# Windowed attention on eight cores: values and sums moved behind the scores, V projected by heads, projections last in the tick

### Which function is being tuned?

```python
def _L0_conv_ref(vid, modulator, w_qkv, b_qkv, w_proj, b_proj):
    # PS = 8, NUM_HEADS = 4, hd = 16, scale = hd ** -0.5
    x = vid.reshape(t, nh, PS, nw, PS, c)
    x = x.transpose(0, 1, 3, 2, 4, 5).reshape(t * nh * nw, PS * PS, c)
    x = x + modulator[None]
    qkv = jnp.einsum('bnc,dc->bnd', x, w_qkv) + b_qkv
    q, k, v = jnp.split(qkv, 3, axis=-1)
    q = q.reshape(B, N, NUM_HEADS, hd).transpose(0, 2, 1, 3) * scale
    k = k.reshape(B, N, NUM_HEADS, hd).transpose(0, 2, 1, 3)
    v = v.reshape(B, N, NUM_HEADS, hd).transpose(0, 2, 1, 3)
    attn = jnp.einsum('bhnd,bhmd->bhnm', q, k)
    attn = jax.nn.softmax(attn, axis=-1)
    out = jnp.einsum('bhnm,bhmd->bhnd', attn, v)
    out = out.transpose(0, 2, 1, 3).reshape(B, N, c)
    out = jnp.einsum('bnc,dc->bnd', out, w_proj) + b_proj
...
x = x + _L0_conv_ref(_gn(x), ...)     # _gn: group norm, 32 groups
x = x + _L1_conv_ref(_gn(x), W_real, W_imag)
```

### What does the change do?

TensorE's tick becomes: scores, (width transform), values and sums, first half of the transposes, second half, output projection, V, Q/K. The first half of the transposes gets a PSUM bank of its own, the one that V used; V moves into the two projection banks. V is projected by pairs of heads: 16 small matmuls (64 rows by 64 tokens stationary, 32 columns moving) in place of 2 (128 by 128 stationary, 128 moving), so that each partition half holds what its half of `v_diag` needs, and 2 ScalarE instructions copy it instead of 4. The output projection is cut likewise: 8 matmuls of 64 x 64 with 64 columns moving in place of 2 of 128 x 128 with 128 moving; the zero blocks of the block-diagonal weights are no longer multiplied. Each bank of the projections now takes the results of one partition half of the inputs. The width transform's modes go into the last score bank. ScalarE and GpSimd move and mask Q/K one tick later, VectorE normalises one chunk earlier, behind both subtractions, and the semaphores for transposes and exponentials are kept apart by half.

```diff
--- before.py
+++ after.py
...
-            v_diag = sb(early, "v_diag", [P, NC, CH * 2, 2, 2, HD])
+            v_diag = sb(early, "v_diag", [P, NC, 2, CH, 2, 2, HD])
...
-        w_v = sb("w_v", [P, P])
+        w_v = sb("w_v", [P, C])
...
-        qk_banks, score_banks = bank("qk_banks", 2), bank("score_banks", 4)
-        value_bank, v_bank = bank("value_bank"), bank("v_bank")
+        proj_banks, score_banks = bank("proj_banks", 2), bank("score_banks", 4)
+        value_bank, turn_bank = bank("value_bank"), bank("turn_bank")
+        qk_out, v_out, heads_out = (proj_banks[:].rearrange("p (b n) -> p b n", b=2)[:, :, lo:hi]
+                                    for lo, hi in ((0, 2 * P), (2 * P, 3 * P), (3 * P, 4 * P)))
+        v_out = v_out.rearrange("p b (a m) -> p b a m", a=CH)
+        modes_out = score_banks[:, 3 * 512 + 2 * P:3 * 512 + 3 * P]
...
+        turn_ps = [sem(f"turn_ps{u}") for u in range(UN)]
+        probs_ok = [sem(f"probs_ok{u}") for u in range(UN)]
...
-            def project_qk(s, c):
-                if not live(s, -1, c):
-                    return
-
-                wait_item(pe, xt_sum, s, -1, NG, c // 2 + 1)
-                wait_item(pe, qk_ok, s, -1, NC, c)
-                tok = xt[:, (s - 1) % XT, CH * c:CH * (c + 1), :]
-                for i in range(2):
-                    for odd in range(2):
-                        for ab in range(2):
-                            rows, to = slice(64 * ab, 64 * ab + 64), 64 * (ab ^ odd)
-                            o = 512 * odd + P * i
-                            last = nc.tensor.matmul(qk_banks[to:to + 64, o:o + P], w_qk[rows, i, 64 * ab:64 * ab + 64],
-                                                    tok[rows, odd::2, :], start=True, stop=True)
-                last.then_inc(qk_ps, 1)
-
-            def project_v(s, c):
-                if not live(s, -1, c):
-                    return
-
-                wait_item(pe, xt_sum, s, -1, NG, c // 2 + 1)
-                wait_item(pe, vd_ok, s, -1, NC, c)
-                for q in range(2):
-                    tok = xt[:, (s - 1) % XT, CH * c + 2 * q:CH * c + 2 * q + 2].rearrange("p w n -> p (w n)")
-                    last = nc.tensor.matmul(v_bank[:, (2 + q) * P:(3 + q) * P], tok, w_v[:], start=True, stop=True)
-                last.then_inc(v_ps, 1)
-
             def scores(s, t):
                 if not live(s, -1, t):
                     return
 
                 wait_item(pe, kh_ok, s, -1, NC, t + 1)
+                wait_item(pe, shift_ok, s, -1, 2 * NC, 2 * t)
...
-                wait_item(pe, shift_ok, s, -1, 2 * NC, 2 * t)
-                wait_item(pe, probs_ok, s, -1, NU, UN * (t - 1))
                 for twin in range(UP):
-                    for odd in range(2):
+                    for ab in range(2):
                         for half in range(2):
                             for g in range(2):
                                 rows = slice(64 * half + 32 * g, 64 * half + 32 * g + 32)
-                                to, o = 64 * (half ^ odd), 512 * (2 * half + g) + P * twin
+                                to, o = 64 * ab, 512 * (2 * half + g) + P * twin
                                 last = nc.tensor.matmul(score_banks[to:to + 64, o:o + P],
-                                                        qk_sb[rows, t % 4, odd, 0, twin, :],
-                                                        k_heads[rows, t % 4, odd, twin].rearrange("p h n -> p (h n)"),
+                                                        qk_sb[rows, t % 4, ab, 0, twin, :],
+                                                        k_heads[rows, t % 4, ab, twin].rearrange("p h n -> p (h n)"),
                                                         start=True, stop=True)
...
+            def width_transform(s, half):
...
+                if not live(s, -1, 4 * half):
+                    pe.wait_ge(shift_ok, 2 * NC * S)
...
+                            last = nc.tensor.matmul(modes_out[o:o + 32, :], fwd_w[:, eo, a, :], folded[:, eo, rows, a, :],
...
-                wait_item(pe, probs_ok, s, -1, NU, UN * t + UN)
+                wait_item(pe, heads_ok, s, -1, NC, t)
+                for u in range(UN):
+                    wait_item(pe, probs_ok[u], s, -1, NC, t + 1)
                 wait_item(pe, vd_ok, s, -1, NC, t + 1)
-                wait_item(pe, heads_ok, s, -1, NC, t)
...
                             nc.tensor.matmul(value_bank[o:o + 32, pair * N:pair * N + N],
-                                             v_diag[:, t % NC, 2 * pair + g, ab].rearrange("p h k -> p (h k)"),
+                                             v_diag[:, t % NC, ab, pair, g].rearrange("p h k -> p (h k)"),
                                              probs[:, t % 2, ab ^ (pair % 2), pair // 2, g, ab, :], start=True, stop=True)
...
+            def turn(s, t, u):
+                if not live(s, -1, t):
+                    return
+
+                if u == 0:
+                    wait_item(pe, probs_ok[0], s, -1, NC, t)
+                    wait_item(pe, shift_ok, s, -1, 2 * NC, 2 * t + 1)
+                else:
+                    wait_item(pe, shift_ok, s, -1, 2 * NC, 2 * t + (3 if live(s, -1, t + 1) else 2))
+                    wait_item(pe, probs_ok[1], s, -1, NC, t)
+                for twin in range(UP):
+                    for g in range(2):
+                        o = (2 * twin + g) * P
+                        last = nc.tensor.transpose((turn_bank, score_banks)[u][:, o:o + P],
+                                                   shifted[:, t % 2, u, g, twin].rearrange("p h n -> p (h n)"),
+                                                   ident[:])
+                last.then_inc(turn_ps[u], 1)
 
             def project_out(s, c):
                 off, r = ended(c)
                 if not live(s, off):
                     return
 
-                wait_item(pe, heads_ok, s, off, NC, NC)
-                wait_item(pe, x1_ok, s, off, PS, r)
                 if live(s, -1, c - 1):
                     wait_item(pe, qk_ok, s, -1, NC, c)
+                    wait_item(pe, vd_ok, s, -1, NC, c)
+                wait_item(pe, x1_ok, s, off, PS, r)
+                wait_item(pe, heads_ok, s, off, NC, NC)
                 for i in range(2):
-                    tok = heads[:, (s + off) % 2, 2 * r + i].rearrange("p w j -> p (w j)")
-                    last = nc.tensor.matmul(qk_banks[:, 512 * i + 3 * P:512 * i + 4 * P], tok, w_out[:], start=True, stop=True)
+                    for half in range(2):
+                        for ab in range(2):
+                            rows = slice(64 * ab, 64 * ab + 64)
+                            tok = heads[rows, (s + off) % 2, 2 * r + i].rearrange("p w j -> p (w j)")[:, 64 * half:64 * half + 64]
+                            last = nc.tensor.matmul(heads_out[64 * half:64 * half + 64, ab, C * i:C * i + C], tok,
+                                                    w_out[rows, C * ab:C * ab + C], start=True, stop=True)
                 last.then_inc(out_ps, 1)
+
+            def project_v(s, c):
+                if not live(s, -1, c):
+                    return
+
+                wait_item(pe, qk_ok, s, -1, NC, c)
+                wait_item(pe, vd_ok, s, -1, NC, c)
+                wait_item(pe, xt_sum, s, -1, NG, c // 2 + 1)
+                for pair in range(CH):
+                    for h in range(2):
+                        for ab in range(2):
+                            rows = slice(64 * ab, 64 * ab + 64)
+                            nc.tensor.matmul(v_out[64 * h:64 * h + 64, ab, pair], xt[rows, (s - 1) % XT, CH * c + pair, :],
+                                             w_v[rows, 2 * HD * h:2 * HD * h + 2 * HD], start=True, stop=True)
+
+            def project_qk(s, c):
+                if not live(s, -1, c):
+                    return
+
+                tok = xt[:, (s - 1) % XT, CH * c:CH * (c + 1), :]
+                for i in range(2):
+                    for odd in range(2):
+                        for ab in range(2):
+                            rows, to = slice(64 * ab, 64 * ab + 64), 64 * (ab ^ odd)
+                            last = nc.tensor.matmul(qk_out[to:to + 64, ab, P * i:P * i + P], w_qk[rows, i, 64 * ab:64 * ab + 64],
+                                                    tok[rows, odd::2, :], start=True, stop=True)
+                last.then_inc(qk_ps, 1)
 
             def tick(s, c):
                 scores(s, c - 2)
-                if c in (3, 7) and live(s, -3):
-
-                    wait_item(pe, y_ok, s, -3, 2, c // 4 + 1)
+                if c in (2, 6):
+                    width_transform(s, c // 4)
+                values(s, c - 4)
+                turn(s, c - 3, 0)
+                turn(s, c - 3, 1)
                 project_out(s, c)
                 project_v(s, c)
                 project_qk(s, c)
-                if c in (2, 6):
-                    width_transform(s, c // 4)
-                turn(s, c - 3)
-                values(s, c - 4)
 
```

(185 more changed lines are left out.)

### What does the profiler show before the change?

The page is one execution under the profiler, slowest core; times in us unless marked ns, Lnnn a source line. Parts: engine busy times, 40 slices in busy tenths (PEclk is TensorE's granted clock), DMA queues, the critical chain, the costliest instruction groups (busy, mean ns, idle before and its releaser), DMA issues. The chain is left out here.

```text
span 2893.4 us, 137318 instructions; the slowest of 8 cores (2865.5 to 2893.4 us)
## 1 busy us (share of the span) xinstructions
PE 2742.8 (95%) x57838; PEld 1938.2 (67%) x57838; DVE 2016.1 (70%) x3383; ACT 2068.3 (71%) x5095; POOL 1557.1 (54%) x2058
## 2 busy tenths in 40 slices
PE   8888999999999999999999999999999999997994
PEld 1116777777777777777777777777777777776742
DVE  8995777767677777777777777777777777771263
ACT  5656787778778788888888877888887887871110
POOL 0004666666666666666666666666666666652000
PEclk9998999999999999999999999999999999996555
DMA  9993221121111111111122222222222222215699
GB/s 314 338 313 101 84 89 64 63 63 63 63 63 63 64 54 59 62 57 59 61 78 92 92 88 82 92 93 93 93 93 92 93 92 92 78 51 192 224 324 337
DMA packets 68405, 330.44 MB, mean 114 GB/s; under 512 B 26132, under 2 KB 27028, under 8 KB 31448
## 3 DMA queue, kind: packets, MB, share of 16 engines
q1 hardware_dynamic: 67800, 321.66, 32.5%
HBM read 254.26 MB, written 67.37 MB: 111 GB/s over the span
## 5 line engine op out<-in xcount | busy, mean ns | idle before, releaser
L781 DVE TENSOR_REDUCE peak<-score_banks 128x8 f32<-128x512 f32 x1024 | 702.7, 686 | 601.8 <-PE score_banks L576 601.8
L854 POOL TENSOR_SCALAR k_heads<-qk_sb,b_q,head_mask 128x256 f32<-128x256 f32 x1024 | 557.8, 554 | 607.7 <-ACT qk_sb L730 607.4
L785 DVE TENSOR_TENSOR shifted<-score_banks,peak 128x512 f32<-128x512 f32 x1024 | 708.0, 691 | 35.1
L730 ACT ACTIVATE qk_sb<-qk_banks,b_q 128x512 f32<-128x512 f32 x512 | 354.6, 693 | 415.7 <-PE qk_banks L547 412.9
L592 PE MATMUL score_banks<-ident,shifted 128*128 128x128 f32 x4096 | 560.9, 280 | 11.1 <-issue 6.4
L718 ACT ACTIVATE v_diag<-v_bank 64x128 f32<-64x128 f32 x2048 | 553.2, 270 | 18.0
L692 ACT ACTIVATE probs<-score_banks 128x512 f32<-128x512 f32 x1024 | 552.4, 596 | 12.1 <-PE score_banks L592 11.8
L592 PEld LDWEIGHTS score_banks<-ident,shifted 128*128 128x128 f32 x4096 | 439.1, 140 | 102.1 <-DVE shifted L785 70.3
L880 POOL TENSOR_TENSOR sum_sq<-sum_sq,sq 128x512 f32<-128x512 f32 x256 | 326.2, 1274 | 247.2 <-ACT sq L740 247.2
L889 POOL TENSOR_TENSOR shared<-shared,mod_cur 128x512 f32<-128x512 f32 x256 | 324.9, 1270 | 194.9 <-DVE w_qk L831 194.9
L576 PEld LDWEIGHTS score_banks<-k_heads,qk_sb 32*64 32x64 f32 x16384 | 241.7, 131 | 233.5 <-issue 222.3
(11 more groups left out here) (127 smaller groups left out, 2305.0 us busy)
## 6 DMA issues: line engine op xcount, KB each, us to landing
p_x<-in_x SPq DMA_DIRECT2D x64, 1024.0 KB, 7.6
shared<-in_x_t SPq DMA_DIRECT2D x64, 1024.0 KB, 5.6
xs<-in_x SPq DMA_DIRECT2D x64, 1024.0 KB, 5.6
x<-xs SPq DMA_DIRECT2D x28, 1024.0 KB, 5.6
room<-in_w_mix SPq DMA_DIRECT2D x6, 2176.0 KB, 17.2
shared<-x SPq DMA_DIRECT2D x8, 1024.0 KB, 21.1
early_w<-x SPq DMA_DIRECT2D x8, 1024.0 KB, 17.1
room<-x SPq DMA_DIRECT2D x8, 1024.0 KB, 17.0
```

What stands on the lines that cost most here:

```text
L781: nc.vector.tensor_reduce(peak[:, t % 2, half], rows, axis=AX.X, op=ALU.max).then_inc(peak_ok, 1)
L785: nc.vector.tensor_tensor(shifted[:, t % 2, half].rearrange("p g w h n -> p g (w h) n"), rows, peak[:, t % 2, half].unsqueeze(3).to_broadc ...
L854: last = nc.gpsimd.tensor_scalar(k_heads[:, c % 4, :, :, h, :], qk_sb[:, c % 4, :, 1], b_q[:, 1:2], head_mask[:, h:h + 1], ALU.add, ALU.mult)
```

### How fast was the old version?

| | |
|---|---|
| time, median of 3 runs | 2894.37 us (2887.44 to 2899.38) |
| time of the profiled execution | 2895.22 us |
| its span, slowest of 8 cores | 2893.4 us |
| TensorE busy (matmul / weight load) | 95% / 67% |
| VectorE, ScalarE, GpSimd busy | 70%, 71%, 54% |
| TensorE instructions (matmul records) | 57838 |
| granted TensorE clock, mean of each core | 0.951 to 0.958 |

### What happened to the run time?

Slower: a run takes 9.7% more time than it did.

The changed kernel takes 3179.07 us (median of 4 runs, 3169.04 to 3205.54) against 2895.1 us: a ratio of 1.0973, 95% interval 1.0932 to 1.1013, 284 us slower. In the run of 3205.54 us four cores had a granted clock of 0.80 to 0.81 in place of 0.94, and the ratio leaves it out; the other three took 3169.04 to 3182.01 us. The spans by core in the profiled run are 3144.8 to 3174.3 us.

A forecast was written before the change was run, and what follows sets the result against it. TensorE, 95% busy, and VectorE's chain were taken to bind; a tick of 2.31 + 0.51 + 0.27 + 0.55 + 0.59 = 4.23 us, 0.12 us less, times 512 ticks saves 61 us: 2835 us, range 2745 to 2980.

The forecast's parts named there:

- The price of the short matmuls: TensorE's V and output projections: 17 ns a record with its 64-column weight load, V 0.55 us, output 0.27 us a tick.
- The rival: 64-column weight loads don't overlap between two row halves: about 27 ns each, kernel about 3068 us; slower overall had chance 0.30.
- a side remark: V projection on TensorE: the change was said to remove three quarters of V's moving columns.
- The chain over VectorE: Scores to maximum to subtraction to transpose stays, only for the second half of the transposes, starting at 2.31 us.
- The width transform: Now ahead of the values, it partly fills the 0.16 us wait; the forecast didn't price this.
- ScalarE's copies: Two of ScalarE's four V copies are removed, which the forecast called off the path.

### Why was the prediction wrong?

The forecast was 2835 us, 0.57 for faster, with a tick 0.12 us shorter; measured were 3179 us. The main cause is that TensorE runs out of its own instructions: the change raises TensorE's matmul records from 104 to 144 a tick (each with a weight load of its own), so that it uses up a 256-instruction block of its program in 3.71 us in place of 5.10 us, and the next block isn't there in time. With the original V and output projections put back under the new order, the kernel took 2837.8 us, 2.2% less than before; the short projections cost the rest. That this time lies near the forecast is chance: the forecast had its gain from short projections, and this kernel has none of them.

**The price of the short matmuls: right, a little too high.** The forecast took 17 ns a record, V 0.55 us and output 0.27 us; in an undisturbed tick of the changed kernel they take 0.44 and 0.28 us. The rival, weight loads of 64 columns at 27 ns each, 0.85 us for V, was wrong. So was a side remark, that three quarters of V's moving columns go: a matmul moves 32 in place of 128, but there are 16 in place of 2, 512 columns in place of 256; it is the array work that halves, as each now fills a quarter of the array. The price did not hang on it. The Trainium skill ("TensorE: Matmul & The Clock Gate", section "LDWEIGHTS (loading the stationary operand)") puts a load at its columns over 1.2, in ns, 53 ns for 64: the mixing stage before the change, 356 loads of 64 columns in 19 us at a granted clock of 0.50 or 53 ns each, agrees; V's 14 ns a record at full clock does not.

**The chain over VectorE: right.** The second transposes were forecast to wait for VectorE's subtraction and to start 2.31 us behind the scores. They start 2.27 to 2.28 us behind them, released by VectorE, as in this tick of core 0 after:

```profile
1403.89 0.69 PE L550 MATMUL score_banks<-k_heads,qk_sb 32*64 32x128 f32 x32
1406.17 0.42 PEld L611 LDWEIGHTS score_banks<-ident,shifted 128*128 128x128 f32 x4 [0.21 <-DVE shifted L797]
```

The undisturbed tick is 4.16 us; 4.23 were forecast. V took 0.11 us less than forecast and the second transposes 0.07 us more, 0.58 us up to the output projection in place of 0.51.

**The width transform, left unpriced: a gain left out.** It now lies ahead of the values, and the wait for VectorE shrinks by it. Undisturbed, a tick that has one went from 5.04 to 4.48 us. With three ticks without it to one with it, the undisturbed tick fell from 4.52 to 4.24 us, 0.28 us x 512 = 143 us. Had that been all, the kernel would have come out near 2750 us, by my estimate.

**The missing term: where TensorE's instructions come from.** This is the step that failed. The forecast counted 40 more records a tick as array and issue time only. They are also 80 instructions. In the changed kernel the mean tick is 5.15 us, 0.91 us over the undisturbed one, against 0.07 us before: (0.91 - 0.07) x 512 = 430 us. 430 lost less 143 gained is 287 us, against a measured loss of 284. The trace has the turnaround of a block in three parts (core 0, medians): 1.44 us from a block's first instruction to the start of the next block's packet, 1.05 us to its landing, and 1.39 us from landing to the first instruction at a pause: 3.88 us. From its first instruction to its last a block took 5.10 us before and 3.71 us after. The first part varies most, 0.91 us at the 5th and 3.60 at the 95th percentile, so that even 4.6 us a block leaves some pauses.

Besides the run with both projections in their original form, three bear it out. With V whole (116 records) the kernel took 2941.3 us; with the output projection whole (132 records) 3018.5 us, 161 us less than the changed kernel with 0.21 us more a tick in undisturbed ticks; with V whole and 14 tiny matmuls that compute nothing of use (144 records again) 3281.2 us, 340 us more than without them, of which their own time, 0.34 us a tick, is 174 us. TensorE's pauses over 0.5 us were 81, 186 and 190 us in these, and 397 us in the changed kernel. More array time or a bad order would have wanted the first of these runs no faster, or the second slower, and neither holds.

**Part of the 430 us is the clock.** After a pause of 2.06 us, which ended at 740.61 us, the granted clock was 0.50 for 3.4 us, that is 1.2 GHz in place of 2.4. Windows of core 0 after, around that pause (the columns behind the window: its length, the busy time of five engines with their instructions, granted clock, DMA share, GB/s):

```profile
737.00:740.00 3.00, 1.55 (x75) 1.14 (x68) 0.69 (x2) 2.06 (x5) 2.33 (x2) 1.00 0.22 30
741.00:743.00 2.00, 2.00 (x60) 1.70 (x56) 1.59 (x3) 0.61 (x2) 0.00 (x0) 0.50 0.78 324
743.00:745.00 2.00, 2.00 (x26) 1.02 (x18) 1.12 (x3) 1.05 (x3) 1.09 (x2) 0.75 0.17 35
745.00:748.00 3.00, 3.00 (x138) 2.25 (x138) 1.69 (x4) 2.11 (x5) 1.06 (x2) 1.00 0.03 5
```

From 1000 to 2000 us the clock was 1.00 before the change (first line) and 0.98 after it (second line):

```profile
1000.00:2000.00 1000.00, 995.01 (x23628) 750.10 (x23624) 734.73 (x1314) 814.58 (x2135) 664.23 (x876) 1.00 0.22 77
1000.00:2000.00 1000.00, 869.43 (x28724) 643.52 (x28718) 670.43 (x1165) 694.95 (x1505) 592.04 (x777) 0.98 0.19 66
```

From 300 to 2500 us core 0 has 31 stretches at 0.50 after the change, 113 us together, and 4 before it, 17 us; each begins within 1.5 us of the end of a long pause. Half speed can cost at most half of such a stretch, so on this core I estimate the clock at no more than about 48 us of the 430. No run measured it by itself. The pauses over 0.5 us are 397 - 41 = 356 us.

**ScalarE's copies: off the path, as forecast, though no run changed them alone.** Two copies of V a tick in place of four took 387.7 us in place of 553.2, and nothing gained by it shows: ScalarE was 71% busy before and is 63% busy now, and its copies wait for TensorE for 320 us. With V whole and all four copies back the kernel was 238 us faster.

What stays open: why a packet starts sometimes 0.9 and sometimes 3.6 us into a block. The trace has a hint. Of 509 blocks of core 0 after, 367 began with no packet of the data queue starting within 1 us of them, and there the median was 1.36 us and the 95th percentile 2.49; for the other 142 they were 2.06 and 4.11 us. That goes together and is not shown to be the cause, as no run varied the data traffic.

### What carries over to other kernels?

On an engine that is busy all the time, count instructions beside their time: here a block of 256 had to last clearly longer than about 4 us. At 4.61 us, 56 instructions a microsecond, the pauses over 0.5 us were 81 us, at 4.13 us, 62 a microsecond, 186 us, and at 3.71 us, 69 a microsecond, 397 us. The sign in a profile is a large "issue" idle in the middle of a run of matmuls, more bytes on the instruction queue, and less busy time over a longer span. Cutting a matmul into quadrants, to skip zeros or to save another engine a copy, saves array time and costs instructions. Change order and form in separate steps: the order alone was worth 2.2% here, and the forms hid it.

### What did the runs show of the hardware that I had not expected?

- TensorE's program comes in packets of 16384 bytes, one for each 256 instructions; at the pauses it was the packet started during the running block that TensorE waited for. From a block's first instruction to the use of the next took 3.88 us (sum of medians), about 1.4 us of it behind the packet's landing. The kernel before, at 5.10 us a block, lost only 41 us a core in pauses over 0.5 us.
- Matmuls with small weights and few columns moving go at 12 to 14 ns a record, weight load and all: 28 records of 32 x 32 with 2 columns in 0.34 us, 32 of 64 x 64 with 32 columns in 0.44 us. With 128 columns moving 64 x 64 took 36 ns a record (Q/K, 16 in 0.58 us).
- A change of form seems to cost time by itself, as the starts show it; why is open. Whole V took 0.54 us behind a whole output projection and 0.64 us behind a quadrant one; with whole V, the step from transposes to a quadrant output projection and through it took 0.58 + 0.39 us, to a whole one 0.49 + 0.45 us. So short forms saved only where they followed one another: the short output projection saves 0.21 us a tick beside short V (4.37 to 4.16 us), and costs 0.14 us beside whole V (4.35 to 4.49 us).
